# Context products of the second attention in two halves by keys, one step apart, and their copy moved behind an exponential

**Profile.** One profiled execution on the slowest core, in us unless ns is written; L12 is line 12 of the kernel. 1 busy time (PEld: TensorE's weight loads), 2 busy tenths in 40 slices (PEclk: granted clock), 3 DMA queues, 4 the chain that ended last, 5 costly groups with the idle time before them and its releaser, 6 DMA issues.

```text
span 185.9 us, 3440 instructions; the slowest of 8 cores (181.7 to 185.9 us)
## 1 busy us (share of the span) xinstructions
PE 163.4 (88%) x1183; PEld 130.6 (70%) x1183; DVE 121.2 (65%) x310; ACT 100.6 (54%) x246; POOL 48.8 (26%) x57
## 2 busy tenths in 40 slices
PE   7969989999989999995978687999869899999980
PEld 5747679988777988985968586656545554558860
DVE  0168992955779659588485738486555999246762
ACT  2048375778786667653322155071598877872220
POOL 2004865997003213356344300010030000010111
PEclk9987999999999999999799998799999999999999
DMA  5999984930000000000000000000000000000001
GB/s 169 257 291 171 314 294 153 321 121 7 0 0 4 0 0 0 4 0 0 5 2 0 0 4 0 0 0 2 1 6 2 2 6 7 2 4 0 0 0 60
DMA packets 5717, 10.26 MB, mean 55 GB/s; under 512 B 1852, under 2 KB 3268, under 8 KB 5572
## 3 DMA queue, kind: packets, MB, share of 16 engines
q1 hardware_dynamic: 5412, 8.99, 16.5%
q10 hardware_dynamic: 288, 1.05, 2.0%
HBM read 9.71 MB, written 0.26 MB: 54 GB/s over the span
## 4 chain that ended last, share of the span: by engine, by line
PE 57%; DVE 22%; issue 8%; ACT 6%; DMA 4%; POOL 1%; SPq 0%; POOLq 0%; DVEq 0%; ACTq 0%
PE bank L482 12%; PE bank L543 6%; DMA xT<-in_xT 4%; PE bank L513 4%; PE bank L675 4%; DVE nmax L1403 4%; PE bank L713 3%; PE bank L729 3%; DVE sk L1252 3%; PE bank L778 2%; PE bank L498 2%; DVE sq L1289 2%; PE bank L465 2%; PE bank L614 2%; PE bank L700 2%
## 5 line engine op out<-in xcount | busy, mean ns | idle before, releaser
L1403 DVE TENSOR_REDUCE nmax<-bank 128x2 f32<-128x512 f32 x32 | 21.7, 688 | 8.1 <-PE bank L675 7.9
L383 POOL TENSOR_TENSOR ln_rstd<-ln_mv,half 128x2 f32<-128x2 f32 (+1 forms) x8 | 5.0, 628 | 63.8 <-DVE ln_mv L1326 63.8
L950 ACT ACTIVATE eq<-bank,bq_neg 128x256 f32<-128x256 f32 x32 | 15.1, 473 | 8.6 <-PE bank L482 8.0
L1053 ACT ACTIVATE probs<-bank 128x512 f32<-128x512 f32 x32 | 18.3, 594 | 2.6 <-PE bank L700 2.2
L482 PE MATMUL bank<-xT_hi,wq_lo 128*128 128x256 f32 x64 | 19.5, 304 | 0.0
L1265 DVE SCALAR_TENSOR_TENSOR sq<-bank,bq,eq 128x256 f32<-128x256 f32 x32 | 15.1, 478 | 5.1 <-ACT eq L954 5.0
L1289 DVE TENSOR_TENSOR sq<-sq,bank 128x256 f32<-128x256 f32 x32 | 12.5, 407 | 8.5 <-PE bank L527 8.5
L482 PE MATMUL bank<-xT_lo,wq_hi 128*128 128x256 f32 x64 | 17.8, 279 | 0.0
L482 PE MATMUL bank<-xT_hi,wq_hi 128*128 128x256 f32 x64 | 17.8, 278 | 0.0
L675 PE MATMUL bank<-ks,qs 48*128 48x256 f32 x64 | 14.3, 320 | 2.8 <-DVE nmax L1403 1.3
L675 PEld LDWEIGHTS bank<-ks,qs 48*128 48x128 f32 x64 | 8.9, 184 | 9.8 <-issue 6.7
(11 more groups left out here) (231 smaller groups left out, 435.8 us busy)
## 6 DMA issues: line engine op xcount, KB each, us to landing
sq<-in_wqT SPq DMA_DIRECT2D x4, 512.0 KB, 9.6
wo<-in_woT SPq DMA_DIRECT2D x1, 2048.0 KB, 16.1
raw<-in_wqkv SPq DMA_DIRECT2D x1, 768.0 KB, 4.3
raw<-in_win SPq DMA_DIRECT2D x1, 648.0 KB, 6.7
xT<-in_xT SPq DMA_DIRECT2D x2, 256.0 KB, 7.2
sq<-in_wkT ACTq DMA_DIRECT2D x1, 512.0 KB, 3.8
sq<-in_wvT ACTq DMA_DIRECT2D x1, 512.0 KB, 7.8
x<-in_x SPq DMA_DIRECT2D x1, 512.0 KB, 9.4
```

The lines of the kernel that those rows point to most:

```text
L950: act.activation(eq[:, i % EXP_RING, :], bank[query_home(i)][:, 0:TH], ACT.Relu, bias=bq_neg[:, h:h + 1], scale=-1.0).then_inc(eq_capped, 1)
L1053: act.activation(probs[:, u % PROBS, :], bank_st[u % 2][:, :], ACT.Exp, scale=SCALE1).then_inc(p_ready, 1)
L1403: dve.tensor_reduce(nmax[:, u // 4, :, u % 4], bank_s[u % 2][:, :].rearrange("p (t n) -> p t n", t=TPH), AX.X, ALU.max, negate=True).then_ ...
```

**Old kernel.**

| | us |
|---|---|
| median of 3 runs | 188.57 |
| lowest, highest | 187.02, 191.16 |
| time of the profiled execution | 187.7 |
| its span on the slowest core (core 2) | 185.9 |
| spans of the 8 cores | 181.7 to 185.9 |
| busy: TensorE matmul (PE) | 163.4 (88%) |
| busy: VectorE (DVE) | 121.2 (65%) |
| busy: ScalarE (ACT) | 100.6 (54%) |
| busy: GpSimd (POOL) | 48.8 (26%) |

**Computes.**

```python
q = (x @ Wq).reshape(B, T, H, hd).transpose(0, 2, 1, 3)     # T 256, H 16, hd 16
k = (x @ Wk).reshape(B, T, H, hd).transpose(0, 2, 1, 3)
v = (x @ Wv).reshape(B, T, H, hd).transpose(0, 2, 1, 3)
logits = jnp.einsum('bhqd,bhkd->bhqk', q, k) / jnp.sqrt(jnp.float32(hd))
weights = jax.nn.softmax(logits, axis=-1)
ctx = jnp.einsum('bhqk,bhkd->bhqd', weights, v)
...
x = _layernorm(x + _L1_attn_ref(x, L1_attn_Wq, L1_attn_Wk, L1_attn_Wv, L1_attn_Wo, L1_attn_bo), axis=-1)
x = _layernorm(x + _L1_ffn_ref(x, L1_ffn_G, L1_ffn_gate_w, L1_ffn_up_w, L1_ffn_down_w, L1_ffn_lora_A, L1_ffn_lora_B), axis=-1)
```

**Modification.**

`context(G)` becomes `context(G, t)`: the eight products of one key tile t each. The half t = 0, with the waits, stays behind the turned scores of v = 4G + 4; the half t = 1, with the signal that ScalarE waits for, stands behind those of v = 4G + 5. For the last group both halves stay together. On ScalarE the copy of the context, which stood ahead of the exponential of v = 4G + 5, now stands behind it.

```diff
--- before.py
+++ after.py
@@ -699,20 +699,21 @@
                 key = slice((TPH * X + t) * P, (TPH * X + t + 1) * P)
                 return pe.matmul(bank_st[u % 2][:, t * TH:(t + 1) * TH], ks[rows_of(par, ROW_TILE), slot, key], qs[rows_of(par, ROW_TILE), slot, :], start=True, stop=True)
 
-            def context(G):
+            def context(G, t):
 
                 X, g = GROUP_TURNS[G]
-                if G == 0:
-                    take(5)
-                pe.wait_ge(v1_ready, X + 1)
-                if G:
-                    pe.wait_ge(ct_ready, G)
-                pe.wait_ge(p_ready, 4 * G + 4)
-                for t in range(TPH):
-                    for j in range(4):
-                        mm = pe.matmul(bank_c[32 * j:32 * j + 32, 0:TH], v1[:, TPH * X + t, 4 * g + j, :],
-                                       probs[:, (4 * G + j) % PROBS, t * TH:(t + 1) * TH], start=t == 0, stop=t == TPH - 1)
-                mm.then_inc(pv_done, 1)
+                if t == 0:
+                    if G == 0:
+                        take(5)
+                    pe.wait_ge(v1_ready, X + 1)
+                    if G:
+                        pe.wait_ge(ct_ready, G)
+                    pe.wait_ge(p_ready, 4 * G + 4)
+                for j in range(4):
+                    mm = pe.matmul(bank_c[32 * j:32 * j + 32, 0:TH], v1[:, TPH * X + t, 4 * g + j, :],
+                                   probs[:, (4 * G + j) % PROBS, t * TH:(t + 1) * TH], start=t == 0, stop=t == TPH - 1)
+                if t == TPH - 1:
+                    mm.then_inc(pv_done, 1)
 
             def turn_context(G):
                 take(1)
@@ -889,7 +890,9 @@
                     last_read[2 + u % 2] = (max_ready, u + 1)
                 G, r = divmod(u - LAG - 4, 4)
                 if r == 0 and 0 <= G < GS:
-                    context(G)
+                    context(G, 0)
+                if r == (0 if G == GS - 1 else 1) and 0 <= G < GS:
+                    context(G, 1)
                 G, r = divmod(u - LAG - 7, 4)
                 if r == 0 and 0 <= G < GS:
                     turn_context(G)
@@ -1189,11 +1192,11 @@
                 if n == 2:
                     gate_exp(1)
             for u in range(US + LAG + 8):
+                if 0 <= u - LAG < US:
+                    exponential(u - LAG)
                 G, r = divmod(u - LAG - 5, 4)
                 if r == 0 and 0 <= G < GS:
                     context_out(G)
-                if 0 <= u - LAG < US:
-                    exponential(u - LAG)
                 G, r = divmod(u - 5, 4)
                 if r == 0 and 0 <= G < GS:
                     shift_out(G)
```

**Predicted.** The prediction took a loop through ScalarE to bound each group of the second attention. Gains of 5 x 0.1 + 0.3, about 0.8 us, less perhaps 0.03 in seven groups, left 0.6 us: 188.0 us, range 186.6 to 189.6.

**After the run.** The kernel now needs 9.4% more time.

The changed kernel takes 206.02 us (median of 7 runs), the kernel before, run beside it, 191.16 us. Some of the seven runs of each are longer than the others (three at 199.3 to 200.2 us before, three at 215.2 to 218.5 us after); over the runs without a disturbed die the ratio is 1.094, with a 95% interval of 1.086 to 1.102. The change makes the kernel slower by 9%, where 0.3% faster was forecast.

The account below looks back on a forecast made before the run.

Parts of the forecast that it names:

- The period is set by a loop through ScalarE at full clock: Second attention: a four-head group takes 3.6 us, set by context products, ScalarE's wait and copies, then exponentials releasing the next context.
- Cost of the split on TensorE, 0.03 us a group: Second attention: one more start of the context's pipeline in each of seven groups, perhaps 0.03 us each.
- 0.1 or more on the slower side: Second attention: splitting might cost TensorE, the fullest engine, 0.1 us or more a group, making the kernel slower.
- The 189.3 us named for the slower side: Whole kernel's time if splitting costs TensorE 0.1 us or more in each of seven groups, with nothing won.
- 0.1 us gained in each of five groups: Second attention, while scores are made: half the products (0.53 us) plus next scores (0.31 + 0.13) replace 1.07 us of products.
- Nothing from the group with the output product: Group from 160.03 to 163.81 us: next scores stand behind 1.06 us of output product in both orders, so no gain.
- 0.3 us from the next: Group from 163.81 to 167.30 us, behind the last scores: it runs on exponentials alone and may give 0.3 us.
- Sum: 0.6 us gained: Second attention: 5 x 0.1 + 0.3, about 0.8 us, less perhaps 0.03 in seven groups; 0.3% of the time.

**Why the prediction was wrong.**

The main cause: with the context products in halves, a core whose TensorE clock has fallen to half (1.2 GHz) doesn't get it back until its last context products or later. The fall itself is in the kernel before. ScalarE is late at 134 to 138 us, as it sums and centres rows there between its copies, TensorE stands idle for 0.62 and 1.05 us, and on one to five of the eight cores of the profiles the granted clock falls to half at 136 to 141 us. With whole contexts it was back within 3.5 us on every core of the profiles that fell; with halves, and no products added, it stayed at half for 48 to 51 us, to 184 to 190 us. One group takes 6.06 us there instead of 3.7 at full clock, and in all that makes 17.7 us between the first and the last context. With the split alone the kernel took 206.6 us, with the later copy on ScalarE alone 189.3 us, and with the idle time filled by products that nobody reads the changed kernel took 187.7 us, and the kernel before with the same filling took 187.7 us too; the clock fell on none of the sixteen cores of these two profiles there.

The steps of the prediction, one by one:

- *The period is set by a loop through ScalarE at full clock.* It holds for cores at full clock only. The page before showed a clock of 1.00 in these stretches of the slowest core, and the prediction took this for given. It is the step that failed. The other cores of the same trace had the sign of it: core 3 stood at half clock from 139 to 142.4 us. The prediction never asked what the change would do to a core in that state.
- *Cost of the split on TensorE, 0.03 us a group, and 0.1 or more on the slower side.* The term was much too small, and no row of the trace before stood behind the 0.03. On a core at full clock, before, two heads' scores in a row behind a whole context cost 1.44 us from the start of the context to the output product (156.02 to 157.46); with the halves apart it is 2.00 us (156.75 to 158.75). So the two further changes between context and scores cost 0.56 us together, 0.28 us each. The 189.3 us named for the slower side had this mechanism, but stayed at full clock.
- *0.1 us gained in each of five groups.* The loop came out as 3.62 to 3.72 us against 3.61 to 3.78 before: no gain, and 0.2 us lost over the five groups. ScalarE's wait moved from the context (0.44 us) to the scores between its halves (0.56 us).
- *Nothing from the group with the output product, 0.3 us from the next.* They lost instead: 4.34 us against 3.77, and 3.64 against 3.47. Behind the last scores TensorE has no room for the further changes.
- *Sum: 0.6 us gained.* At full clock it was 0.9 us lost between the first and the last context (26.4 us against 25.5), and 17.7 us lost on a core at half clock. As the slowest of eight cores counts, and about half of them fell, every run paid the second.

Both halves of one context don't make up for one whole. In the same stretch, behind two products of 128x512 that every version has there, sixteen products in a row took 1.86 us at half clock until the next scores, and eight took 1.01 us, with 0.72 us of scores between the halves. The array does the same sums, but more of the time goes into changes from one kind of product to the other. Two runs with more work in a row had the clock back early: with three spare products of 128x512 behind the first split context, still at half clock, it rose at about 145 us, and 1 of 48 cores was long (a span over 196 us) against 28 of 56 without them; with the first two contexts whole it rose by 144 us on the five cores that fell. That it is the changes between kinds of products that keep the clock down is a reading which fits both, and not shown by itself. Nor is one whole context always enough: one core with the split alone had its last, whole context from 184.0 us on, and the clock back only at 190.1 us.

The Trainium skill, in the page "TensorE: Matmul & The Clock Gate", section "What's actually happening", says that the clock is halved by default and that a monitor of the array's recent work releases it. The two levels and the release by dense work agree with these traces (0.50 until 145.3 us, 1.00 behind the spare products). The Trainium skill, in "Trainium Kernel Development and Optimization", section "Performance Expectations", calls the matmuls' busy time a bad measure of how close a kernel is to its roofline, since they are pipelined. This case agrees as far as it goes: TensorE was busy for 10.00 of 10 us on the core at half clock, which took 44.1 us from the first context to the last, and for 19.71 of 20 us on one at full clock, which took 26.4 us.

What stays open: one core of 32 with the first two contexts whole, and one of 48 with the spare products, was long, for a reason that their profiled executions don't show; the first, with 204.1 us at a mean clock of 0.866, looks like the changed kernel's long cores (204.0 us at 0.865). Four of 256 cores were long in the later runs of the kernel before, in two of 32 runs, at mean clocks of 0.799 to 0.829, and three of its seven runs beside the changed kernel took over 199 us, without a record of their cores. Of the changed kernel's 28 long cores 19 had spans of 200 to 204.3 us, as in the profile; six had 211.9 to 216.6 us and three 196.9 to 198.6 us, and none of these nine was profiled. The two runs with more work in a row were made on another chip than the split alone, and without the changed kernel beside them. Taking away ScalarE's late work itself wasn't tried.

**What to carry to other kernels.**

Look at the granted clock of every core, stretch by stretch, not at the slowest core alone: a short fall that the kernel now mends by itself is a state that a change can make last. When products are set apart on TensorE, count every change between kinds of products where TensorE is the limit (about 0.28 us here), and look whether the clock still comes back behind an idle stretch. The better repair is ahead of it: fill or remove the idle stretch; here that was worth 18 us with the split (206.0 to 187.7 us) and 0.8% without it.

**What the runs showed of the hardware.**

- A granted clock of 0.50 lasted 48 us while the records show TensorE busy without a gap (10.00 of 10 us). It ended around the last context, whose sixteen products stand together: on two cores of the changed kernel at 184.5 us, while these products ran or as they ended, and on the third at 186.7 us, 0.3 us behind them. With the split alone it was 186.4 to 187.2 us on three cores and 190.1 us on the fourth.
- The fall hits some cores and not others in the same execution, and other cores in the next one, with the same program: three, then four of eight, on either die. The same idle stretches of 0.62 and 1.05 us stood on a core of the kernel before that fell (core 3) and on one that didn't (core 0); with both filled none of the sixteen cores of two profiles fell.
- At full clock the change from context products to scores and back costs TensorE about 0.28 us each time where it is the limit. Eight products of 128x256 take 0.57 us until the next scores start, sixteen 1.0 us; at half clock 1.01 and 1.86 us.
- The two parts of this change need each other at full clock. From the start of the first of all 128 context products to that of the last it was 26.2 us before, 27.3 with the later copy alone, 29.1 with the split alone, and 27.1 with both.
